# Prologue of a two-layer graph kernel: four operand buffers for the adjacency, and a new order of its steps on all five engines

**Profile.** One profiled execution on the slowest core, in us unless ns is written; L12 is line 12 of the kernel. 1 busy time (PEld: TensorE's weight loads), 2 busy tenths in 40 slices (PEclk: granted clock), 3 DMA queues, 4 the chain that ended last, 5 costly groups with the idle time before them and its releaser, 6 DMA issues.

```text
span 757.5 us, 12412 instructions
## 1 busy us (share of the span) xinstructions
PE 713.4 (94%) x4216; PEld 623.4 (82%) x4216; DVE 461.8 (61%) x1122; ACT 474.8 (63%) x858; POOL 462.1 (61%) x423
## 2 busy tenths in 40 slices
PE   1887799999999999999999999999999999999996
PEld 1676689788888889888897989888897989888796
DVE  4566657665666667666666756666667665645432
ACT  4428567667676766757776676667766677645442
POOL 2656666757666666756676576657666665753442
PEclk9989899999999999999999999999999999999999
DMA  9755655425663346524754155634455236110111
GB/s 241 151 122 139 141 133 144 115 55 123 156 167 84 78 124 159 137 61 113 175 136 129 36 140 140 167 84 98 119 150 136 56 84 168 57 29 0 29 28 29
DMA packets 99518, 83.92 MB, mean 111 GB/s; under 512 B 8576, under 2 KB 91776, under 8 KB 99456
## 3 DMA queue, kind: packets, MB, share of 16 engines
q1 hardware_dynamic: 96768, 81.56, 44.0%
q10 hardware_dynamic: 2688, 1.57, 0.8%
HBM read 74.71 MB, written 8.39 MB: 110 GB/s over the span
## 4 chain that ended last, share of the span: by engine, by line
PE 75%; DVE 9%; ACT 6%; issue 6%; POOL 3%; DVEq 0%; ACTq 0%; DMA 0%; POOLq 0%
PE att L769 7%; PE att L771 7%; PE att L770 7%; PE agg L769 6%; PE agg L771 6%; PE agg L770 6%; PE bank_s L769 6%; PE bank_s L771 6%; PE bank_s L770 6%; PE bank_t L769 6%; PE bank_t L771 5%; PE bank_t L770 5%; DVE a_t L582 2%; ACT nat L434 2%; DVE pf L749 2%
## 5 line engine op out<-in xcount | busy, mean ns | idle before, releaser
L402 POOL TENSOR_TENSOR lo<-pf,hi 128x512 fp32r<-128x512 f32 x128 | 165.6, 1294 | 204.8 <-ACT hi L541 204.8
L339 POOL TENSOR_TENSOR lo<-a_t,hi 128x512 fp32r<-128x512 f32 x128 | 165.4, 1293 | 30.8 <-ACT hi L440 29.2
L769 PE MATMUL att<-v_hi,hi 128*128 128x258 f32 x512 | 144.9, 283 | 3.3 <-DVE xs L654 3.3
L749 DVE TENSOR_TENSOR pf<-bank_s,a_t 128x512 f32<-128x512 f32 x118 | 81.3, 689 | 106.0 <-ACT bank_s L532 106.0
L771 PE MATMUL att<-v_hi,lo 128*128 128x258 f32 x512 | 144.3, 282 | 0.0
L770 PE MATMUL att<-v_lo,hi 128*128 128x256 f32 x512 | 144.0, 281 | 0.0
L532 ACT ACTIVATE bank_s<-bank_s,gk 128x512 f32<-128x512 f32 x118 | 78.0, 661 | 94.7 <-PE bank_s L771 93.7
L541 ACT ACTIVATE hi<-pf 128x512 fp32r<-128x512 f32 x128 | 80.7, 630 | 71.0 <-DVE pf L749 69.6
L769 PE MATMUL agg<-hi,h_hi 128*128 128x512 f32 x256 | 104.3, 407 | 2.8 <-POOL lo L339 2.8
L440 ACT ACTIVATE hi<-a_t 128x512 fp32r<-128x512 f32 x128 | 80.9, 632 | 39.5 <-PE agg L771 25.9
L769 PEld LDWEIGHTS att<-v_hi,hi 128*128 128x128 f32 x512 | 96.3, 188 | 10.3 <-DVE xs L654 6.3
(11 more groups left out here) (150 smaller groups left out, 1424.4 us busy)
## 6 DMA issues: line engine op xcount, KB each, us to landing
rows<-in_adj_dram SPq DMA_DIRECT2D x124, 256.0 KB, 4.6
nat<-in_adj_dram SPq DMA_DIRECT2D x240, 128.0 KB, 2.7
out_dram<-xs SPq DMA_DIRECT2D x64, 128.0 KB, 2.2
xs<-in_x_dram SPq DMA_DIRECT2D x60, 128.0 KB, 5.0
rows<-in_adj_dram ACTq DMA_DIRECT2D x4, 256.0 KB, 8.1
xs<-in_x_dram ACTq DMA_DIRECT2D x4, 128.0 KB, 5.1
xs<-in_L_gnn_W_dram SPq DMA_DIRECT2D x1, 256.0 KB, 7.4
xs<-in_L_gnn_Wq_w_dram SPq DMA_DIRECT2D x1, 256.0 KB, 6.8
```

The lines of the kernel that those rows point to most:

```text
L339: pool.tensor_tensor(lo[:, 2 + n % 2], a_t[:, n % RING], hi[:, 2 + n % 2], ALU.subtract).then_inc(a_lo_ready, 1)
L402: pool.tensor_tensor(lo[:, w], pf[:, t % 2], hi[:, w], ALU.subtract).then_inc(p_lo_ready, 1)
L749: dve.tensor_tensor(pf[:, t % 2], score_bank(b, t), a_t[:, (TILES * b + t) % RING], ALU.mult).then_inc(p_ready, 1)
L769: pe.matmul(dst, l_hi, r_hi, start=start, stop=False)
```

**Starting point.**

| what | value |
|---|---|
| time, median of 3 runs | 758.92 us (758.85 to 760.65) |
| time of the profiled execution | 759.33 us |
| its span in the profile | 757.5 us |
| TensorE busy | 713.4 us, 94% of the span |
| VectorE busy | 461.8 us, 61% |
| ScalarE busy | 474.8 us, 63% |
| GpSimd busy | 462.1 us, 61% |
| busy tenths of TensorE, first five of 40 slices of 18.9 us | 1 8 8 7 7 |
| granted clock, mean of the span | 0.99 |

**Task.**

```python
h = relu(layernorm(x))
x = x + (adj @ (h @ W + b)) / adj.sum(-1, keepdims=True)          # layer 0
h = relu(layernorm(x))
q, k, v = h @ Wq.T + bq, h @ Wk.T + bk, h @ Wv.T + bv
w = adj * exp(q @ k.T)
x = x + (w / w.sum(-1, keepdims=True)) @ v                         # layer 1
```

**Modification.** The prologue's adjacency tiles (the first 16) use four buffers of `hi` and `lo` in turn; later tiles keep the two of before. VectorE transposes tiles ahead of the residuals of the features. Both "y" projections of the first half follow directly on the weight products, ahead of tile 8, and both of the second half stand ahead of tile 16. The reciprocal of the row sums becomes a step of its own (`invert_sums`), behind `split_products(0)` in the first half. ScalarE's row sums of the second half stand earlier in its list, with their loads ahead of graph 1's first features. The queues of GpSimd, ScalarE and VectorE are reordered to match.

```diff
@@ -217,6 +217,9 @@
         def weight_buf(b, t):
             return t % 4 if b == B - 1 else t % 2
 
+        def adj_buf(n):
+            return n % 4 if n < TILES else 2 + n % 2
+
         def score_bank(b, t):
             return (bank_s[:, :], agg[:, 0], agg[:, 1])[t % 3] if b == B - 1 else bank_s[:, :]
 
@@ -285,9 +288,9 @@
                 sp.dma_start(dst, src.rearrange("(t p) d -> p t d", p=P)).then_inc(weights_in, 16)
             load_rows(2)
             load_rows(3)
-            load_x(1, 0)
             load_nat(0, 4)
             load_nat(0, 5)
+            load_x(1, 0)
             load_rows(4)
             load_x(1, 1)
             load_nat(0, 6)
@@ -336,7 +339,7 @@
 
             def adj_lo(n):
                 pool.wait_ge(a_hi_ready, n + 1)
-                pool.tensor_tensor(lo[:, 2 + n % 2], a_t[:, n % RING], hi[:, 2 + n % 2],
+                pool.tensor_tensor(lo[:, adj_buf(n)], a_t[:, n % RING], hi[:, adj_buf(n)],
                                    ALU.subtract).then_inc(a_lo_ready, 1)
 
             def add_b0(a, pair):
@@ -363,30 +366,30 @@
             pool.wait_ge(ident_ready, 1)
             rstd_x(0, 0)
             adj_lo(0)
+            adj_lo(1)
             rstd_x(0, 1)
-            for n in range(1, 6):
+            for n in range(2, 8):
                 adj_lo(n)
             add_b0(0, 0)
-            adj_lo(6)
+            adj_lo(8)
             add_b0(0, 1)
-            for n in range(7, 11):
+            for n in range(9, 12):
                 adj_lo(n)
             rstd_x1(0, 0)
-            adj_lo(11)
+            adj_lo(12)
             rstd_x1(0, 1)
+            adj_lo(13)
             rstd_x(1, 0)
-            adj_lo(12)
+            adj_lo(14)
             add_b0(0, 2)
-            adj_lo(13)
+            adj_lo(15)
             add_b0(0, 3)
             rstd_x(1, 1)
-            adj_lo(14)
-            adj_lo(15)
             add_bv(0, 0)
+            add_bv(0, 1)
             adj_lo(16)
-            add_bv(0, 1)
+            add_b0(1, 0)
             adj_lo(17)
-            add_b0(1, 0)
             rstd_x1(0, 2)
             adj_lo(18)
             add_b0(1, 1)
@@ -436,8 +439,8 @@
 
             def adj_hi(n):
                 act.wait_ge(a_t_ready, n + 1)
-                act.wait_ge(ah_done, max(n - 1, 0))
-                act.activation(hi[:, 2 + n % 2], a_t[:, n % RING], ACT.Copy).then_inc(a_hi_ready, 1)
+                act.wait_ge(ah_done, max(n - 3, 0) if n < TILES else n - 1)
+                act.activation(hi[:, adj_buf(n)], a_t[:, n % RING], ACT.Copy).then_inc(a_hi_ready, 1)
 
             def g_split(a, c):
                 act.wait_ge(ah_done, nth(TILES, a, KT * c + KT - 1))
@@ -478,49 +481,46 @@
                 act.dma_start(xs[R * g:R * g + R, QT:2 * QT], x_v[0, 1, g]).then_inc(x_got[1], 16)
             for g in range(2, G):
                 act.dma_start(rows[R * g:R * g + R, 1], adj_v[0, 0, 1, g]).then_inc(rows_in[1], 16)
-            h0_relu(0, 0)
-            h0_relu(0, 1)
-            for n in range(6):
+            for n in range(KT):
+                h0_relu(0, n)
                 adj_hi(n)
-                h0_relu(0, n + 2)
-            adj_hi(6)
-            adj_hi(7)
+            adj_hi(8)
+            adj_hi(9)
+            g_split(0, 0)
             act.wait_ge(sums_done, 1)
             act.activation(sums[:, :], bank_s[:, :], ACT.Copy).then_inc(sums_ready, 1)
-            g_split(0, 0)
-            for n in range(8, 11):
-                adj_hi(n)
+            adj_hi(10)
+            adj_hi(11)
+            row_sums(0, 4)
+            row_sums(0, 5)
             h1_relu(0, 0)
-            adj_hi(11)
+            adj_hi(12)
+            adj_hi(13)
             h1_relu(0, 1)
-            adj_hi(12)
+            adj_hi(14)
             side_hi(("h", 0, 0))
             side_hi(("h", 0, 1))
-            adj_hi(13)
+            adj_hi(15)
+            row_sums(0, 6)
+            row_sums(0, 7)
             h0_relu(1, 0)
             side_hi(("z", 0, 0))
             side_hi(("z", 0, 1))
-            adj_hi(14)
-            row_sums(0, 4)
+            h0_relu(1, 1)
             side_hi(("v", 0, 0))
             side_hi(("v", 0, 1))
-            adj_hi(15)
-            row_sums(0, 5)
-            h0_relu(1, 1)
-            g_split(0, 1)
-            row_sums(0, 6)
+            h0_relu(1, 2)
             side_hi(("v", 0, 2))
             side_hi(("v", 0, 3))
+            g_split(0, 1)
             adj_hi(16)
-            row_sums(0, 7)
-            h0_relu(1, 2)
+            h0_relu(1, 3)
             adj_hi(17)
-            h0_relu(1, 3)
-            h0_relu(1, 4)
             h1_relu(0, 2)
             adj_hi(18)
+            h0_relu(1, 4)
+            h1_relu(0, 3)
             row_sums(1, 0)
-            h1_relu(0, 3)
             adj_hi(19)
 
             for b in range(B):
@@ -588,6 +588,8 @@
                     dve.wait_ge(g_hi_ready, nth(4, a, 2 * c + k))
                     dve.tensor_tensor(g_lo[:, k], agg[:, k], g_hi[:, k],
                                       ALU.subtract).then_inc(g_lo_ready, 1)
+
+            def invert_sums(a, c):
                 if a > 0 or c > 0:
                     dve.wait_ge(rsum_ready, nth(KT, a, QT * c + QT - 1 - QT))
                     dve.reciprocal(rinv0[:, :], rsum[:, QT * c:QT * c + QT]).then_inc(rinv0_ready, 1)
@@ -687,51 +689,51 @@
             dve.memset(wv_hi[:, :, C + 1:VW].bitcast(F32), 0.0)
             dve.memset(wv_lo[:, :, C + 1:VW].bitcast(F32), 0.0)
             stats_x(0, 0, 4)
-            h0_split(0, 0)
-            h0_split(0, 1)
             transpose_tile(0)
             transpose_tile(1)
-            h0_split(0, 2)
+            h0_split(0, 0)
             transpose_tile(2)
             stats_x(0, 4, 8)
-            transpose_tile(3)
-            for r in range(3, 8):
+            h0_split(0, 1)
+            for r in range(2, 7):
+                transpose_tile(r + 1)
                 h0_split(0, r)
-                if r > 3:
-                    transpose_tile(r)
+            h0_split(0, 7)
             split_w()
             transpose_tile(8)
+            transpose_tile(9)
             g_rest(0, 0)
-            transpose_tile(9)
+            transpose_tile(10)
+            transpose_tile(11)
             split_products(0)
-            transpose_tile(10)
+            invert_sums(0, 0)
+            layer0_end(0, 0)
+            transpose_tile(12)
+            layer0_end(0, 1)
             split_products(1)
-            layer0_end(0, 0)
-            transpose_tile(11)
-            layer0_end(0, 1)
-            transpose_tile(12)
+            transpose_tile(13)
             stats_x(1, 0, 4)
-            transpose_tile(13)
+            transpose_tile(14)
             side_lo(("h", 0, 0))
             side_lo(("h", 0, 1))
-            transpose_tile(14)
+            transpose_tile(15)
+            stats_x(1, 4, 8)
             h0_split(1, 0)
-            stats_x(1, 4, 8)
-            transpose_tile(15)
             side_lo(("z", 0, 0))
             side_lo(("z", 0, 1))
+            h0_split(1, 1)
             side_lo(("v", 0, 0))
             side_lo(("v", 0, 1))
-            h0_split(1, 1)
             transpose_tile(16)
-            g_rest(0, 1)
             side_lo(("v", 0, 2))
             side_lo(("v", 0, 3))
+            h0_split(1, 2)
+            g_rest(0, 1)
+            invert_sums(0, 1)
             transpose_tile(17)
-            h0_split(1, 2)
+            h0_split(1, 3)
             layer0_end(0, 2)
             transpose_tile(18)
-            h0_split(1, 3)
             layer0_end(0, 3)
             h0_split(1, 4)
             transpose_tile(19)
@@ -755,6 +757,7 @@
                     side_lo(side_at(b, t, 1))
                     if t in (5, 13) and b + 1 < B:
                         g_rest(b + 1, t // KT)
+                        invert_sums(b + 1, t // KT)
                     side_lo(side_at(b, t, 2))
                     if t in STATS and b + 2 < B:
                         stats_x(b + 2, *STATS[t])
@@ -795,8 +798,8 @@
 
             def sum_rows(n):
 
-                pe.matmul(bank_s[:, :], ones_r[:, :], hi[:, 2 + n % 2], start=(n == 0), stop=False)
-                return pe.matmul(bank_s[:, :], ones_r[:, :], lo[:, 2 + n % 2], start=False,
+                pe.matmul(bank_s[:, :], ones_r[:, :], hi[:, adj_buf(n)], start=(n == 0), stop=False)
+                return pe.matmul(bank_s[:, :], ones_r[:, :], lo[:, adj_buf(n)], start=False,
                                  stop=(n == KT - 1))
 
             def turn_sums():
@@ -840,7 +843,7 @@
                 for k in range(CH):
                     ch = slice(P * k, P * k + P)
                     mm = three(agg[:, k], h0_hi[:, m, ch], h0_lo[:, m, ch],
-                               hi[:, 2 + n % 2], lo[:, 2 + n % 2], m == 0, m == KT - 1)
+                               hi[:, adj_buf(n)], lo[:, adj_buf(n)], m == 0, m == KT - 1)
                 mm.then_inc(ah_done, 1)
 
             def values(b, t):
```

(9 more changed lines are left out.)

**Outcome.** Run time went down by 1.3%.

The changed kernel takes 749.97 us (median of 4 runs, 748.71 to 752.21); the kernel before took 759.78 us beside it (median of 4 runs). The ratio is 0.9868, 95% interval 0.9849 to 0.9886. The profiled execution has a span of 746.9 us against 757.5: 10.6 us less. TensorE is busy for 708.1 us (95%) instead of 713.4, for the same 4216 matmuls.

What follows compares the result with a forecast made beforehand. TensorE was taken to set the time, so only its idle time in the prologue could shrink: 4.1 + 2.8 + 1.3 + 3.4 - 0.4 - 1.2 = 10.0 us, giving 749.0 us, range 744.5 to 754.0.

Steps and rivals of the forecast that it cites:

- TensorE sets the time: Whole kernel: TensorE is busy 656.5 of 672.0 us from 85.5 us on, so a shorter prologue saves nearly as much.
- First eight tiles: Prologue start: ScalarE's copies wait for two operand buffers; with four they run ahead, winning 4.1 us of 4.3.
- The wait of 2.1 us behind the weight products and two short ones: Wait placed before tile 10, plus two short ones: gone, as tiles 8 to 11 are prepared during weight products; 2.8 us.
- new waits: Reordered queues of the prologue: an allowance of 1.2 us lost to waits that the new order brings.
- Early row sums: Projection at 73 us, waiting 3.6 us behind a reciprocal: ScalarE's sums come early, winning about 1.3 us.
- Both projections ahead of tile 16: Before the second half's transposes: the 3.9 us wait shrinks to about 0.5, its second projection coming earlier; 3.4 us won.
- The reciprocal behind four copies and residuals: Reciprocal at 41.20 us: now stands behind four copies and residuals, costing the first projection about 0.4 us.

**Why the prediction was right, and where its terms were wrong.**

**The outcome.** A gain of 10.0 us was forecast, to 749 us; measured were 749.97 us, a ratio of 0.9868 (0.9849 to 0.9886), and 10.6 us in the profiled spans. That TensorE sets the time and that a shorter prologue comes off the end in full held: behind the prologue the stretch of 672 us has 656.2 us of TensorE time, against 656.5 before.

**The main cause** is that TensorE gets the prologue's tiles without gaps, and that takes four operand buffers and the new order together. With the four buffers alone the kernel took 756.47 us (0.9958 of before), with the new order alone 762.12 us (1.0022), with both 749.97 us (0.9868). TensorE has done the first eight tiles at 29.92 us instead of 35.72 (32.57 with the buffers alone, 33.45 with the order alone; two executions of the same lists differ there by up to 1 us), which is 5.8 of the 10.6 us; the next 2 us come up to the first half's h transposes. One reason why the two parts need each other is that the new lists put copies and residuals of later tiles ahead of the layer norm's steps. With two buffers these copies wait for tiles that TensorE now reaches only behind both projections: ScalarE waited 10.0 us for one, GpSimd's residual 10.2 us behind it, and the layer norm's pow, next in GpSimd's list, began at 49.1 us instead of 40.6. Moving the layer norm's steps ahead in that kernel took away the transposes' 4.3 us wait for ScalarE and won back 2.65 us. It still took 9.5 us more than the changed kernel: in its trace 2.8 us are lost by the weight products, 2.5 more up to the h transposes, where tile 10 waits 2.2 us because its copy now stands behind a normalising step, and 3.3 more up to the second half's projection, which waits 4.9 us instead of 3.3. Those parts were read from the trace and not isolated.

**First eight tiles, forecast 4.1 us, measured 5.6 (and 0.2 at the start).** The prediction put all 4.3 us of waits between these tiles down to the two operand buffers. That holds for about 2.3 us of them. The longest, 1.79 us ahead of tile 1, was GpSimd's list: tile 1's residual stood behind a pow that waited 3.04 us for statistics. GpSimd's timeline in the kernel before (start, us, instruction, idle before and releaser):

```profile
16.61 1.01 POOL L325 TENSOR_TENSOR rstd<-ve,mhalf 128x4 f32<-128x4 f32 x1 [3.04 <-DVE nm L576]
...
17.85 2.51 POOL L339 TENSOR_TENSOR lo<-a_t,hi 128x512 fp32r<-128x512 f32 x2
```

With the four buffers alone this wait was still 1.79 us; it went with the order, which puts that residual ahead of the pow. The size, too, was read too small. The waits that the profile prints are counted from the modelled end of a matmul, and back to back the next one starts before that end. In the kernel before (start, us, instruction, idle before and releaser):

```profile
22.58 0.39 PE L770 MATMUL agg<-lo,h_hi 128*128 128x512 f32 x1
22.80 0.40 PE L771 MATMUL agg<-hi,h_lo 128*128 128x512 f32 x1
23.59 0.47 PE L798 MATMUL bank_s<-hi,ones_r 128*128 128x512 f32 x1 [0.38 <-POOL lo L339]
23.89 0.39 PE L799 MATMUL bank_s<-lo,ones_r 128*128 128x512 f32 x1
```

Starts are about 0.23 us apart back to back; the wait of 0.38 us made it 0.79, and the next step 0.30. So this wait cost 0.56 + 0.07 = 0.63 us where 0.38 is printed, 0.25 us more. By that estimate five waits of 4.3 us in sum cost 4.3 + 5 x 0.25 = 5.6 us.

**The wait of 2.1 us behind the weight products and two short ones, 2.8 us, forecast gone because the tiles are prepared early.** They went. The long one was ahead of tile 11 and not of tile 10 as I wrote, and the buffers had no part in it: with them alone it was still 1.96 us. The transpose of tile 11 stood behind the first layer end, and its copy behind the layer norm's step. The new order moved both; with the order but two buffers 0.8 us of wait remain, ahead of tile 10. In the changed kernel 1.1 us came back as a wait for ScalarE ahead of the h transposes, which is nearly all of the 1.2 us that the forecast allowed for new waits. That both projections follow directly on the weight products matters as well: with the second one back behind tile 8 the kernel took 754.5 us, 4.5 more.

**Early row sums, forecast 1.3 us off the 3.6 us wait of the second half's projection: 0.3 us measured (3.3 us are left).** I took the reciprocal behind ScalarE's row sums for the link that binds, and expected the aggregate's copy and residual alone to remain. The changed lists put these behind the value steps and one more normalising step. ScalarE's copy starts at 59.95 us, right behind the value copies, and VectorE reaches the residual only at 61.57 us; its timeline in the changed kernel:

```profile
60.91 0.41 DVE L646 TENSOR_TENSOR v_lo<-bank_s,v_hi 128x256 fp32r<-128x256 f32 x1
61.23 0.41 DVE L559 TENSOR_TENSOR h_lo<-hf,h_hi 128x256 fp32r<-128x256 f32 x1
61.57 1.27 DVE L589 TENSOR_TENSOR g_lo<-agg,g_hi 128x512 fp32r<-128x512 f32 x2
```

With the row sums alone put back the kernel took 750.8 us, which its spread does not separate from 750.0, and this wait was not longer (2.6 us). What grew was the wait ahead of the second half's h transposes, from 4.3 to 5.2 us: there the late row sums hold up the layer's end.

**Both projections ahead of tile 16, forecast 3.4 us off the 3.9 us wait ahead of the second half's h transposes: nothing, the wait is 4.3 us.** The step that failed is "since its second projection now comes ahead of tile 16": the projection was not what bound. The chain that ended last in the changed kernel, in order of time (start, us, step):

```profile
66.96 0.72 POOL rstd L334
67.74 0.20 POOL nmr L337
67.94 1.69 issue
69.67 1.27 POOL lo L342
70.94 1.40 POOL xs L349
72.34 0.68 POOL rstd L334
```

The statistics that the last pow (`rstd`) needs were ready at 69.6 us, but GpSimd had tile 18's residual (1.27 us) and a bias addition (1.40 us) ahead of the pow in its list. With the pow ahead of the two, that wait fell to 1.6 us, though a later one grew by 1.4 us and the time was 749.7 us, the same.

**The reciprocal behind four copies and residuals, forecast 0.4 us lost: 0.5 us.** The lead shrinks from 5.80 to 5.32 us at the first projection, so this term was right.

**What the sum left out: 5.3 us of busy time.** The waits in the prologue fell by 5.3 us, not by the 10 of my sum; the total came out right because terms that were too large and one that was missing cancelled, which is luck. Part of the missing one is what each restart costs beyond its printed wait (1.3 us in the first eight tiles). Another part, by the windows of the two profiled executions, is TensorE's clock, which was at its lower level for less time in the changed kernel's. TensorE's windows with a lowered clock, before (start and end, length, busy and count, granted clock, DMA share, GB/s):

```profile
40.00:44.00 4.00, 3.63 (x23) 0.76 0.25 55
44.00:48.00 4.00, 4.00 (x21) 0.82 0.01 2
52.00:56.00 4.00, 3.58 (x12) 0.57 1.19 229
72.00:76.00 4.00, 3.35 (x14) 0.60 1.14 239
84.00:88.00 4.00, 2.69 (x10) 0.80 0.73 170
88.00:92.00 4.00, 3.51 (x15) 0.77 1.13 237
```

and after, besides the two of 36 to 44 us (0.66 and 0.91):

```profile
72.00:76.00 4.00, 1.54 (x7) 0.85 0.76 184
76.00:80.00 4.00, 3.13 (x13) 0.72 1.11 237
```

Before, the clock was at 1.2 GHz (0.57 as a mean) behind the wait for tile 11, where a 128x512 matmul took 0.63 us instead of 0.39, and again behind the 3.6 us wait (0.60); after, the windows of 52 to 56 us and of the same projection (60 to 64 us) read 1.00. The Trainium skill ("TensorE: Matmul & The Clock Gate", section "What's actually happening") says that the gate passes the full or half rate by how busy the engine has recently been; the lowered windows behind these two waits agree. In full-rate time the windows of before lack 4 us x 1.68 = 6.7 us and those after 4 us x 0.86 = 3.4 us, part of it idle anyway, so up to 3.3 us of the difference between these two executions are the clock. No run isolated it, and the medians need not contain it: the two executions of the changed kernel nearest to its median (749.88 and 750.06 us) had a mean granted clock of 0.988, against 0.993 in the profiled one (748.71 us) and 0.990 in the profiled one of the kernel before. With the clock at 0.988 the changed kernel is still 9.8 us faster than the median before.

**What to carry to other kernels.**

Operand buffers and the order of in-order lists are one decision: running ahead in the lists without buffers makes every step behind the early ones wait for them, and buffers without the reordered lists leave the waits that were never for a buffer. Before a wait is counted as won, follow the other engines' lists to the step that releases it: two of four terms here failed, and 1.8 us of a third were put down to the wrong cause, because a queue and not the dependency that was moved ended the wait. A short wait of a pipelined engine costs more than the profile prints, and behind a long one the clock was in some executions at its lower level as well.

**What the hardware showed that I had not expected.**

Lists that are the same to that point reach the weight products at 29.92, 30.95 and 31.39 us (starts 13.55, 13.58 and 14.15 us), because the first tiles run at the lower clock for a different time. The last 128x512 matmul of 0.63 us starts at 16.25 us in the first and at 18.42 us in the second; between the first two, with first starts 0.03 us apart, this alone makes 1.0 us. The granted clock of the profile does not show it: it prints 1.00 for 12 to 16 us, where 128x512 matmuls take 0.63 us. Nor does the length of a wait tell the level behind it: the second half's projection ran at full rate behind a wait of 3.31 us (its 128x256 matmuls took 0.28 us), while in the run with the row sums put back the granted clock was 0.60 in the window of the same projection, behind a wait of 2.64 us.

VectorE's residual of the features (128x256, two inputs from SBUF) has no fixed price. In the changed kernel (start, us, instruction) it took 0.37 us inside a pow of GpSimd over 128x4, 0.83 to 1.12 us while GpSimd's residuals ran without a pause, and 1.44 us beside its bias additions:

```profile
15.86 0.37 DVE L559 TENSOR_TENSOR h_lo<-hf,h_hi 128x256 fp32r<-128x256 f32 x1
...
17.15 0.83 DVE L559 TENSOR_TENSOR h_lo<-hf,h_hi 128x256 fp32r<-128x256 f32 x1
...
57.45 1.44 DVE L559 TENSOR_TENSOR h_lo<-hf,h_hi 128x256 fp32r<-128x256 f32 x1 [0.22 <-ACT h_hi L429]
```

```profile
15.06 1.12 POOL L328 TENSOR_TENSOR rstd<-ve,mhalf 128x4 f32<-128x4 f32 x1 [0.18 <-DVE nm L576]
...
16.41 8.50 POOL L342 TENSOR_TENSOR lo<-a_t,hi 128x512 fp32r<-128x512 f32 x6
...
56.02 2.59 POOL L356 TENSOR_TENSOR xs<-xs,bv_all 128x512 f32<-128x512 f32 x2
```

The Trainium skill ("SBUF — State Buffer", section "SBUF: two separate sides") says that a VectorE instruction with two SBUF inputs and a GpSimd instruction that reads SBUF exclude each other for a whole instruction. The rows beside GpSimd's 128x512 instructions agree with it; the 0.37 us row does not, since it lies wholly inside the pow, whose inputs are in SBUF as well. Residuals that GpSimd runs without a pause thus lengthened VectorE's list in this kernel; what that cost the kernel was not measured.
